# The pathway block of a first layer multiplied in single precision, from two buffers, instead of as high and low fp16 parts

## The chip, the core and the metric

The kernel runs on one core of a Trainium2 chip. The metric is the device time of one execution in microseconds (us). TensorE multiplies into PSUM; VectorE, ScalarE and GpSimd work on SBUF (the first two on PSUM as well); SyncE issues most of the DMAs. In the profile they are PE (with PEld for its weight loads), DVE, ACT, POOL and SP.

## What is computed

2048 tokens of width 256 pass a conditioning block, then a mixture of eight experts (two per token). The change lies in the conditioning block, whose core is, for each token,

```python
h = _ln(x, pw_g[pathway_ids], pw_b[pathway_ids])        # pathway
h = _ln(h, cp_g[compartment_ids], cp_b[compartment_ids])
t = _ln(x, tm_g[time_steps], tm_b[time_steps])
m = x + memory_row;  n = x + noise_row;  r = x + resource_row   # one row per batch
s = _ln(x, ms_g[scale_type], ms_b[scale_type])
w = softmax(aw)
cat = concatenate([w[0]*h, w[1]*t, w[2]*m, w[3]*n, w[4]*r, w[5]*s])   # 6 * 256 wide
c = _ln(silu(cat @ int_W1 + int_b1) @ int_W2 + int_b2, int_g, int_be)
```

`_ln` is a layer norm with gain and bias. The product with `int_W1` is the first layer. Its six blocks of 256 rows are handled apart: the three with a plain `x` are one product with the sum of their weights, the biases go into a small table that is added with one-hot rows, and three blocks with gains remain, `t`, `s` and `h`. The router, the top two experts and the experts' feed-forward layers follow.

## The kernel before

The tokens are worked on in eight groups of 256 (`NG` = 8, two tiles of 128 each). Every engine runs its own program; `groups(eng, group)` writes groups 0, 1, 6 and 7 out and runs 2 to 5 in a loop. Semaphores tie the engines together. What stands in a group's code for one engine is the order in which that engine works; a waiting instruction holds all that stand behind it on its engine. The names are in lines of the listing below.

For group g the first layer needs three products with gains, n = 0 (`t`), 1 (`s`), 2 (`h`, the pathway block):

- TensorE turns the normalized rows (`flip_tokens` for x, `flip_pathway` for h, L1278) and makes the gains by one-hot products (`gains_of`, L1271).
- ScalarE copies the turned rows out of PSUM (`turned_x`, `turned_h`, L655).
- VectorE multiplies rows and gains into `inputs` (`gained`, L985), one buffer.
- ScalarE writes their fp16 part (`input_high`, L717: blocks 0 and 1 in one step, block 2 in another), GpSimd the rest of the value, also in fp16 (`input_low`, L489, one step per block). Both parts have two buffers.
- TensorE multiplies each block as three fp16 products, high by high, high by low and low by high, for two slices k of the contraction: six products of 256 columns for each half f of the output (`first_layer`, L1306). The x block is two products in single precision (L1298), the table one (L1309).

The weights' fp16 parts are made once before the loop: ScalarE writes `w1_hi` (L694), GpSimd `w1_lo` (L539), three blocks each.

Around it, in the same group, VectorE normalizes the x rows of group g+2 (`norm_x`, L942), applies the pathway's gain and bias and takes the statistics (`pathway`, L955, L959 to L974), takes statistics of the second layer's result (`variance_x_c`, L912 to L934), and splits a piece of the first expert's weights (`split_low`, L1024). GpSimd makes reciprocal deviations (L421) and the affine end of the second layer (L497, L499, L503). GpSimd's order in group g is: L421 and L427 for x and c, L503, L497, L499, low part n=0 of g+1, L421 and L427 for h of g+2, low parts n=1 and n=2 of g+1. TensorE's is: `flip_tokens` of g+1, first half f=0, `flip_pathway` of g+1, half f=1, `flip_c`, gains of g+2, second layer (L1317, L1318), router product of g-1 (L1333).

Ahead of the loop VectorE finishes three small side networks (L865 to L875, six rows), makes one-hot rows (L1032) and the table (L1053 to L1057); GpSimd gathers pathway rows by indirect DMAs (L415) between its other steps.

Of the kernel before, what the change touches and what calls it, by code (L numbers as in the profile page):

```python
# [25 lines left out]
P = 128  # L26
B, S, D = 2, 1024, 256
# [4 lines left out]
GW = GT * P  # L32
KC = D // P
# [4 lines left out]
NS = NSLOT + 1  # L38
# [19 lines left out]
def moe_program(nc, x, x_cols, pw_table, pw_ids, id_rows, row_codes, gains, bias_t, state_t, mlp_w1, mlp_w2,  # L58
                mlp_cols, mlp_rows, int_w1, int_w2, router_t, rows, moe_w, out):
    ctx = ExitStack()  # L60
    with ctx:
# [80 lines left out]
        IN = 3 * KC * GW  # L142
        inputs = early_hi[:, 0:IN].rearrange("p (k n) -> p k n", k=3 * KC)
        in_hi = early_hi[:, IN:2 * IN].bitcast(F16).rearrange("p (b k n) -> p b k n", b=2, k=3 * KC)
        in_lo = early_hi[:, 2 * IN:3 * IN].bitcast(F16).rearrange("p (b k n) -> p b k n", b=2, k=3 * KC)
# [4 lines left out]
        area_r = early_hi[:, 0:3 * IN]  # L150
# [61 lines left out]
        w1_hi = spare_hi[:, 9 * D:12 * D].bitcast(F16).rearrange("p (i k d) -> p i k d", i=3, k=KC)  # L212
        w1_lo = spare_lo[:, 9 * D:12 * D].bitcast(F16).rearrange("p (i k d) -> p i k d", i=3, k=KC)
# [197 lines left out]
        def _(pool):  # L411
# [93 lines left out]
            def group(g):  # L505
# [15 lines left out]
                if has(g + 1):  # L521
                    input_low(g + 1, 1)
                    input_low(g + 1, 2)
# [120 lines left out]
        def _(act):  # L644
# [41 lines left out]
            for i in (1, 5, 0, 2, 3):  # L686
                if i == 2:
                    act.wait_ge(w1_more_in, 16)
                act.activation(w1[:, i], w1[:, i], ACT.Copy, scale=mix[:, 14 + i:15 + i]).then_inc(w1_scaled, 1)
                if i == 0:  # L690
                    turned_h(0)
                    act.wait_ge(w1_scaled, 3)
                    for n, block_n in enumerate((1, 5, 0)):
                        act.activation(w1_hi[:, n], w1[:, block_n], ACT.Copy).then_inc(w1_high, 1)  # L694
# [16 lines left out]
            def input_high(g, first, last):  # L711

                act.wait_ge(inputs_ready, g * 3 + last)
                if has(g - 2):
                    act.wait_ge(mid_done, g * KC - KC)
                cut = slice(first * KC, last * KC)
                act.activation(in_hi[:, ds(g & 1, 1), cut].rearrange("p a k n -> p (a k) n"), inputs[:, cut],  # L717
# [27 lines left out]
            def group(g):  # L745
# [12 lines left out]
                if has(g + 1):  # L758
                    turned_h(g + 1)
                    input_high(g + 1, 0, 2)  # L760
# [6 lines left out]
                if has(g + 1):  # L767
                    input_high(g + 1, 2, 3)
# [8 lines left out]
            input_high(0, 0, 2)  # L777
            input_high(0, 2, 3)
# [59 lines left out]
        def _(dve):  # L838
# [137 lines left out]
            def gained(g, n):  # L976
# [260 lines left out]
        def _(pe):  # L1237
# [51 lines left out]
            def first_layer(g, f):  # L1289
                cut = slice(f * P, (f + 1) * P)  # L1290
                for n in range(3):
                    if n == 2:
# [4 lines left out]
                        for k in range(KC):  # L1297
                            mm(ps_mid[:, f], w1x[:, k, cut],  # L1298
                               x_tr[:, ds(g & (NXT - 1), 1), k * GW:(k + 1) * GW].rearrange("p a n -> p (a n)"),
                               start=False, stop=False)  # L1300
                    if f == 0:
                        pe.wait_ge(in_lo_ready, g * 3 + n + 1)
# [89 lines left out]
            pe.wait_ge(w1_low, 3)  # L1392
# [192 lines left out]
```

## Time and profile before

| | us |
|---|---|
| median of 3 runs | 494.43 |
| lowest, highest | 492.49, 495.75 |
| the profiled execution | 497.02 |
| its span, first to last instruction | 495.0 |
| PE busy | 432.2 (87%) |
| PEld busy | 386.2 (78%) |
| DVE busy | 282.7 (57%) |
| POOL busy | 245.2 (50%) |
| ACT busy | 215.2 (43%) |
| first-layer products on PE (L1306), 192 of them | 35.6 |
| low parts on POOL (L489), 24 of them | 30.7 |

The profile is of one execution. The preparation takes the first 36 us, the group loop lies between about 36 and 142 us, the routing up to about 172, and the experts run from there to the end. In a row of the timeline the first number is the start of a group of like instructions, the second the time from the start of the first to the end of the last; "[2.01 <-POOL w_hi L489]" says that the engine stood idle 2.01 us before it and what ended that. A duration includes time in which an instruction that has been started is held up. The clock is that granted to TensorE, 1.00 being 2.4 GHz and 0.50 being 1.2 GHz.

### The profile page before, as it was taken

To read this page: it belongs to the slowest core of one execution; us is meant where nothing else is said; L and a number is where in the kernel's file an instruction comes from. 1 tells how busy PE (TensorE), PEld (TensorE's weight loads), DVE (VectorE), ACT (ScalarE), POOL (GpSimd) and SP (SyncE) were. 2 spreads that over 40 slices of the span, in tenths; PEclk is the share of its full clock that TensorE was granted. 3 is DMA by queue.
4 is the path that set the end of the run, shared out by engine and by line. 5 is a ranking of instruction groups with operands and counts; after the bars stand their busy time and mean duration, and the time that the engine had idled before them with its cause. 6 is when DMAs were issued, how large, how long until landed. Compare 5 with 4: busy or idle time off the path is not lost.

```text
span 495.0 us, 15171 instructions
## 1 busy us (share of the span) xinstructions
PE 432.2 (87%) x5204; PEld 386.2 (78%) x5205; DVE 282.7 (57%) x582; ACT 215.2 (43%) x361; POOL 245.2 (50%) x305
## 2 busy tenths in 40 slices
PE   2767979888997989999999999957899997999980
PEld 2345757767863789999999999957799997999970
DVE  1788888998629455555555555552256566233320
ACT  2723535555562035555555545443255545333320
POOL 4966875776856204544444544441144444434321
PEclk9989979989999799999999999988799999999995
DMA  7996251110014403355435543550416521121220
GB/s 235 353 334 236 80 205 41 42 42 23 21 44 149 154 7 104 83 160 163 116 75 161 159 121 73 160 161 14 140 32 162 157 34 34 23 33 32 31 33 11
DMA packets 18043, 52.45 MB, mean 106 GB/s; under 512 B 2822, under 2 KB 11398, under 8 KB 15916
## 3 DMA queue, kind: packets, MB, share of 16 engines
q1 hardware_dynamic: 9964, 38.49, 22.9%
q0 software_dynamic: 8048, 13.51, 13.8%
q8 instruction: 24, 0.39, 0.3%
q14 instruction: 7, 0.06, 0.0%
HBM read 45.30 MB, written 8.91 MB: 110 GB/s over the span
## 4 chain that ended last, share of the span: by engine, by line
PE 60%; issue 2%; DVE 2%; DMA 1%; ACT 1%; POOL 0%; ACTq 0%; DVEq 0%; POOLq 0%
PE bank L1439 38%; PE bank L1449 17%; PE bank L1427 2%; PE bank L1417 1%; PE bank L1249 1%; DVE area_h L1207 1%; DMA out<-area_n,idx_end 1%; PE bank L1412 1%; DVE area_h L1212 0%; POOL out L638 0%; ACT w_hi L698 0%; DVE w_lo L1024 0%; ACT area_h L800 0%; ACT area_n L809 0%; ACT area_h L794 0%
## 5 line engine op out<-in xcount | busy, mean ns | idle before, releaser
L1439 PE MATMUL bank<-area_h,w_hi 128*128 128x128 f16 x2240 | 196.0, 222 | 14.6 <-issue 7.8
L1439 PEld LDWEIGHTS bank<-area_h,w_hi 128*128 128x128 f16 x2240 | 154.4, 99 | 17.6 <-issue 14.3
L1439 PE MATMUL bank<-area_h,w_lo 128*128 128x128 f16 x1120 | 156.2, 222 | 0.0
L1449 PE MATMUL bank<-w_hi,area_h 128*128 128x256 f16 x560 | 103.2, 273 | 0.6 <-DVE area_h L1212 0.6
L800 ACT ACTIVATE area_h<-area_h 128x512 f16<-128x512 f32 x70 | 44.1, 630 | 124.4 <-DVE area_h L1207 107.2
L584 POOL DMA_INDIRECT rows_of<-c_rows,idx_next x33 | 37.0, 1121 | 108.0 <-PE bank L1427 108.0
L1439 PEld LDWEIGHTS bank<-area_h,w_lo 128*128 128x128 f16 x1120 | 87.7, 99 | 0.0
L1024 DVE SCALAR_TENSOR_TENSOR w_lo<-staged,w_hi (+1 forms) x64 | 61.0, 988 | 41.0 <-ACT w_hi L698 40.9
L1449 PE MATMUL bank<-w_lo,area_h 128*128 128x256 f16 x280 | 76.4, 273 | 0.0
L621 POOL DMA_INDIRECT out<-area_n,idx_now x33 | 52.7, 1598 | 28.2 <-DMA rows_of<-c_rows,idx_next 15.4
L1212 DVE TENSOR_TENSOR area_h<-area_h 128x512 f16<-128x512 f32 x70 | 48.1, 687 | 25.2 <-ACT area_h L800 25.2
L1207 DVE SCALAR_TENSOR_TENSOR area_h<-bank,area_h 128x512 f32<-128x512 f32 x70 | 47.9, 684 | 24.5 <-PE bank L1439 24.5
L698 ACT ACTIVATE w_hi<-staged (+1 forms) x64 | 53.0, 842 | 17.5 <-issue 17.5
L1449 PEld LDWEIGHTS bank<-w_hi,area_h 128*128 128x128 f16 x560 | 54.9, 98 | 6.6 <-DVE area_h L1212 0.9
L794 ACT ACTIVATE area_h<-bank 128x512 f32<-128x512 f32 x70 | 40.9, 584 | 41.8 <-PE bank L1439 41.8
L1104 DVE COPY area_h<-bank 128x512 f16<-128x512 f16 x36 | 15.3, 424 | 65.5 <-PE bank L1427 65.5
L1306 PE MATMUL bank<-w_hi 128*128 128x256 f16 (+1 forms) x192 | 35.6, 284 | 10.4 <-POOL w_hi L489 10.0
L489 POOL TENSOR_TENSOR w_hi<-w_hi 128x512 f16<-128x512 f32 (+1 forms) x24 | 30.7, 1299 | 5.7 <-ACT w_hi L717 5.6
L1306 PEld LDWEIGHTS bank<-w_hi 128*128 128x128 f16 x192 | 19.2, 102 | 17.3 <-issue 10.4
L421 POOL TENSOR_TENSOR rstd<-var_eps,neg_half 128x2 f32<-128x2 f32 (+1 forms) x19 | 17.7, 930 | 26.2 <-DVE neg_mean L974 17.8
L589 POOL COPY idx_next<-gather_i 128x1 int32 (+1 forms) x33 | 26.7, 808 | 7.1 <-DMA rows_of<-c_rows,idx_next 6.7
L1449 PEld LDWEIGHTS bank<-w_lo,area_h 128*128 128x128 f16 x280 | 27.5, 98 | 2.4
(199 smaller groups left out, 571.8 us busy)
## 6 DMA issues: line engine op xcount, KB each, us to landing
staged<-in_moe_w SPq DMA_DIRECT2D x16, 1536.0 KB, 7.2
c_rows<-w_lo SPq DMA_DIRECT2D x8, 256.0 KB, 2.2
area_h<-in_x SPq DMA_DIRECT2D x1, 1536.0 KB, 16.5
area_x<-in_x_cols SPq DMA_DIRECT2D x5, 256.0 KB, 2.8
w_hi<-in_mlp_w SPq DMA_DIRECT2D x1, 768.0 KB
w_lo<-in_int_w SPq DMA_DIRECT2D x1, 768.0 KB, 12.7
area_x<-in_x_cols SPq DMA_DIRECT2D x1, 768.0 KB, 15.9
w_hi<-in_id_rows SPq DMA_DIRECT2D x1, 576.0 KB, 19.2
```

What stands on the lines that cost most here:

```text
L489: pool.tensor_tensor(in_lo[:, ds(g & 1, 1), cut].rearrange("p a k n -> p (a k) n"), inputs[:, cut], in_hi[:, ds(g & 1, 1), cut].rearrange( ...
L584: pool.indirect_dma_start(rows_of[:, place, :], None, c_dram, bass.IndirectOffsetOnAxis(ap=index, axis=0))\
L621: pool.indirect_dma_start(out, bass.IndirectOffsetOnAxis(ap=idx_now[:], axis=0), y_now, None, compute_op=ALU.add).then_inc(scattered, 16)
L698: act.activation(w_hi[:, ds((q & (NBUF * NPC - 1)) * PW, PW)], staged[:, ds((q & (NPC - 1)) * PW, PW)], ACT.Copy, scale=W_SCALE).then_inc( ...
L794: act.activation(silu_g[:, h, :], ps_gate[h][:, :], ACT.Silu, scale=1.0 / W_SCALE).then_inc(silu_done, 1)
L800: act.activation(h_hi[:, h * HF:(h + 1) * HF, :], hidden[:, h, :].rearrange("p (c n) -> p c n", c=HF), ACT.Copy).then_inc(h_hi_done, 1)
L1024: v.scalar_tensor_tensor(w_lo[:, at], staged[:, ds((q & (NPC - 1)) * PW, PW)], W_SCALE, w_hi[:, at], ALU.mult, ALU.subtract).then_inc(lo_s ...
L1207: v.scalar_tensor_tensor(hidden[:, h, :], ps_up[h][:, :], H_SCALE / W_SCALE, silu_g[:, h, :], ALU.mult, ALU.mult).then_inc(hidden_done, 1)
L1212: v.tensor_tensor(h_lo[:, h * HF:(h + 1) * HF, :], hidden[:, h, :].rearrange("p (c n) -> p c n", c=HF), h_hi[:, h * HF:(h + 1) * HF, :], A ...
L1306: mm(ps_mid[:, f], w[:, n, k, cut], part, start=(n + k + i == 0), stop=False)
L1439: last = mm(ps[:, f * P:(f + 1) * P], part[:, col:col + P], rows[:, xp * KC + k, :], start=(i == 0), stop=(i == 3 * KC - 1))
L1449: last = mm(y, hid[:, f, :], w[:, at:at + D], start=(f + i == 0), stop=(f == FC - 1 and i == 2))
```

## The change

The pathway block (n=2) is no longer split. `gained` writes it in single precision into `h_in`, which has two buffers, and `first_layer` multiplies it with the weights `w1[:, 0]` in single precision, two products for each half f in the place of six in fp16. `input_high` makes one step per group, `input_low` two instead of three, and the fp16 parts of the weights cover two blocks instead of three. The counts that the semaphores are compared with follow. TensorE waits for `inputs_ready` ahead of the pathway block, and `gained` n=2 waits for the products of two groups before (`mid_done`) since it now writes the buffer that they read.

```diff
-        IN = 3 * KC * GW
+        IN = 2 * KC * GW
...
+        h_in = early_hi[:, 3 * IN:4 * IN].rearrange("p (b k n) -> p b k n", b=2, k=KC)
...
             def input_low(g, n):
-                pool.wait_ge(in_hi_ready, g * 2 + (1 if n < 2 else 2))
+                pool.wait_ge(in_hi_ready, g + 1)
...
                 if has(g + 1):
                     input_low(g + 1, 1)
-                    input_low(g + 1, 2)
...
-            for i, block_i in enumerate((1, 5, 0)):
+            for i, block_i in enumerate((1, 5)):
                 pool.wait_ge(w1_high, i + 1)
                 pool.tensor_tensor(w1_lo[:, i], w1[:, block_i], w1_hi[:, i], ALU.subtract).then_inc(w1_low, 1)
             gather_pw([8])
-            for n in range(3):
+            for n in range(2):
                 input_low(0, n)
...
-            def input_high(g, first, last):
-                act.wait_ge(inputs_ready, g * 3 + last)
+            def input_high(g):
+                act.wait_ge(inputs_ready, g * 3 + 2)
...
-                if has(g + 1):
-                    input_high(g + 1, 2, 3)
...
                 if n == 2:
                     dve.wait_ge(hturn_ready, g + 1)
-                if has(g - 1):
-                    dve.wait_ge(in_lo_ready, g * 3 + n - 2)
-                v.tensor_tensor(inputs[:, n * KC:n * KC + KC], h_turned if n == 2 else x_turned, gain_tr[n], ALU.mult)\
-                    .then_inc(inputs_ready, 1)
+                    if has(g - 2):
+                        dve.wait_ge(mid_done, g * KC - KC)
+                    v.tensor_tensor(h_in[:, ds(g & 1, 1)].rearrange("p a k n -> p (a k) n"), h_turned, gain_tr[n], ALU.mult)\
+                        .then_inc(inputs_ready, 1)
...
+                        if f == 0:
+                            pe.wait_ge(inputs_ready, g * 3 + 3)
+                        for k in range(KC):
+                            mm(ps_mid[:, f], w1[:, 0, k, cut], h_in[:, ds(g & 1, 1), k].rearrange("p a n -> p (a n)"),
+                               start=False, stop=False)
+                        continue
```

GpSimd ahead of the loop, before (L539 are the weights' low parts, L489 the low parts of group 0, L415 the gathers):

```order
L534 TENSOR_TENSOR side_rs<-side_ve,neg_half 6x1
L415 DMA area_x<-in_pw_table,pw_idx 128x512
L539 TENSOR_TENSOR w_lo<-w_lo,w_hi 128x512 x3
L415 DMA area_x<-in_pw_table,pw_idx 128x512
L489 TENSOR_TENSOR w_hi<-w_hi 128x512 x3
L545 TENSOR_TENSOR router_g<-router_sb,cols 128x16
```

The same place after the change (L416 are the gathers, L490 the low parts):

```order
L534 TENSOR_TENSOR side_rs<-side_ve,neg_half 6x1
L416 DMA area_x<-in_pw_table,pw_idx 128x512
L539 TENSOR_TENSOR w_lo<-w_lo,w_hi 128x512 x2
L416 DMA area_x<-in_pw_table,pw_idx 128x512
L490 TENSOR_TENSOR w_hi<-w_hi 128x512 x2
L545 TENSOR_TENSOR router_g<-router_sb,cols 128x16
```

One low part of the weights and one of the inputs are gone; nothing else moved.

TensorE in the first half of group 1, before, from the x block on (L1298) to the turning of the pathway rows (L1278):

```order
L1298 MATMUL bank<-area_x,w_lo 128x256 x2
L1306 MATMUL bank<-w_hi 128x256 x2
L1306 MATMUL bank<-w_hi,w_lo 128x256
L1306 MATMUL bank<-w_hi 128x256 x2
L1306 MATMUL bank<-w_hi,w_lo 128x256
L1309 MATMUL bank<-onehot,table 128x256
L1278 MATMUL bank<-ident,area_n 128x128 x4
```

And after the change (L1304 is the pathway block, L1315 the table):

```order
L1298 MATMUL bank<-area_x,w_lo 128x256 x2
L1304 MATMUL bank<-w_hi,w_lo 128x256 x2
L1315 MATMUL bank<-onehot,table 128x256
L1278 MATMUL bank<-ident,area_n 128x128 x4
```

Six products have become two, at the same place. In the loop GpSimd's order ends, after the reciprocal deviation of h, with one low part (n=1) instead of two, and ScalarE's group has one step of `input_high` instead of two.

## Rows read from the trace of the kernel before

**Rows 1.** Busy time in one stretch: start:end, length, PE, PEld, DVE, ACT, POOL, clock, DMA.
```profile
93.75:106.76 13.01, 11.00 (x85) 9.32 (x83) 12.35 (x35) 7.12 (x13) 9.95 (x10) 1.00 0.14 40
```

**Rows 2.** Timeline of group 4, first part: start, length, engine, line, operation.
```profile
94.92 2.27 POOL L489 TENSOR_TENSOR w_hi<-w_hi 128x512 f32 x2
96.05 1.17 DVE L933 TENSOR_SCALAR var_eps<-mean_var 128x2 f32<-128x2 f32 x1
96.22 0.41 PE L1306 MATMUL bank<-w_hi 128*128 x2 [2.01 <-POOL w_hi L489]
96.52 0.57 ACT L655 ACTIVATE area_n<-bank 128x512 f32<-128x512 f32 x1
98.56 0.60 PE L1278 MATMUL bank<-ident,area_n 128*128 128x128 f32 x4
99.60 0.59 ACT L655 ACTIVATE area_n<-bank 128x512 f32<-128x512 f32 x1
100.22 0.69 DVE L985 TENSOR_TENSOR w_hi<-area_n,bank 128x512 f32<-128x512 f32 x1
```

**Rows 3.** Timeline, DVE and POOL: one row near 40 us, then group 4, second part.
```profile
40.45 0.69 DVE L955 TENSOR_TENSOR area_n<-area_n,area_x 128x512 f32<-128x512 f32 x1
...
100.83 1.17 DVE L1024 SCALAR_TENSOR_TENSOR w_lo<-staged,w_hi  x1
101.26 1.69 POOL L499 TENSOR_TENSOR w_lo<-w_lo,rows_sb 128x512 f32<-128x512 f32 x1
101.92 1.57 DVE L955 TENSOR_TENSOR area_n<-area_n,area_x 128x512 f32<-128x512 f32 x1
102.91 1.61 POOL L489 TENSOR_TENSOR w_hi<-w_hi 128x512 f32 x1
103.76 1.30 DVE L959 TENSOR_TENSOR area_n<-area_n,area_x 128x512 f32<-128x512 f32 x1
```

**Rows 4.** Timeline of TensorE's blocks, group 2 and group 4, and DVE's wait in group 2.
```profile
69.79 1.91 PE L1298 MATMUL bank<-area_x,w_lo 128*128 x4
71.50 0.63 PE L1306 MATMUL bank<-w_hi 128*128 x2
72.78 0.42 PE L1309 MATMUL bank<-onehot,table 96*128 x1
74.72 0.69 DVE L985 TENSOR_TENSOR w_hi<-area_n,bank 128x512 f32<-128x512 f32 x1 [2.24 <-ACT area_n L655]
...
96.89 1.05 PE L1298 MATMUL bank<-area_x,w_lo 128*128 x4
97.79 0.38 PE L1306 MATMUL bank<-w_hi 128*128 x2
98.44 0.28 PE L1309 MATMUL bank<-onehot,table 96*128 x1
```

**Rows 5.** Timeline of DVE, POOL and PE ahead of the loop and in group 0.
```profile
24.91 4.36 DVE L874 TENSOR_TENSOR w_lo<-w_lo 6x256 f32<-6x256 f32 x1
25.62 3.38 POOL L539 TENSOR_TENSOR w_lo<-w_lo,w_hi 128x512 f16<-128x512 f32 x3
36.81 1.20 POOL L489 TENSOR_TENSOR w_hi<-w_hi 128x512 f16<-128x512 f32 x1
36.92 1.24 DVE L942 TENSOR_SCALAR area_n<-area_h,mean_var,rstd 128x256 f32<-128x256 f32 x1
40.27 0.28 PE L1309 MATMUL bank<-onehot,table 96*128 96x256 bf16 x1 [1.02 <-DVE table L1057]
47.23 0.79 DVE L942 TENSOR_SCALAR area_n<-area_h,mean_var,rstd 128x256 f32<-128x256 f32 x2 [0.38 <-POOL rstd L421]
```

**Rows 6.** Waits from 36 to 140 (total, times, longest); PE's end of loop; DVE there.
```profile
PE bank L1306 <- POOL w_hi L489: 10.0, 7, 3.3
122.77:141.55 18.78, 17.80 (x128) 1.00 0.08 29
141.75 0.76 DVE L917 BATCH_NORM_STATS2 stats<-bank 128x6 f32<-128x256 f32 x2 [6.52 <-PE bank L1318]
```

More of the change, by code:

```diff
@@ L140, in moe_program @@
         gains3 = early(2 * D)[0:ROWS].bitcast(BF16)
-        IN = 3 * KC * GW
-        inputs = early_hi[:, 0:IN].rearrange("p (k n) -> p k n", k=3 * KC)
-        in_hi = early_hi[:, IN:2 * IN].bitcast(F16).rearrange("p (b k n) -> p b k n", b=2, k=3 * KC)
-        in_lo = early_hi[:, 2 * IN:3 * IN].bitcast(F16).rearrange("p (b k n) -> p b k n", b=2, k=3 * KC)
+        IN = 2 * KC * GW
+        inputs = early_hi[:, 0:IN].rearrange("p (k n) -> p k n", k=2 * KC)
+        in_hi = early_hi[:, IN:2 * IN].bitcast(F16).rearrange("p (b k n) -> p b k n", b=2, k=2 * KC)
+        in_lo = early_hi[:, 2 * IN:3 * IN].bitcast(F16).rearrange("p (b k n) -> p b k n", b=2, k=2 * KC)
+        h_in = early_hi[:, 3 * IN:4 * IN].rearrange("p (b k n) -> p b k n", b=2, k=KC)
         c_t = early_hi[:, EW - KC * GW:].rearrange("p (k n) -> p k n", k=KC)
         bias_sb = early_hi[:, EW - KC * GW - 6 * KC * ROWS:EW - KC * GW].rearrange("p (i k r) -> p i k r", i=6, k=KC)
-        area_r = early_hi[:, 0:3 * IN]
+        area_r = early_hi[:, 0:NA * (P + 4 * NS) // 2]
         col_hot = area_r[:, 0:NA * P // 2].bitcast(F16).rearrange("p (r a) -> p r a", r=P)
@@ L210, in moe_program @@
         side_y = spare_lo[0:SB, 3 * D:4 * D]
[L212 to L213 removed]
+        w1_hi = spare_hi[:, 9 * D:11 * D].bitcast(F16).rearrange("p (i k d) -> p i k d", i=2, k=KC)
+        w1_lo = spare_lo[:, 9 * D:11 * D].bitcast(F16).rearrange("p (i k d) -> p i k d", i=2, k=KC)
         gain_f = spare_lo[0:ROWS, 4 * D:8 * D]
@@ L692, in _ @@
                     act.wait_ge(w1_scaled, 3)
-                    for n, block_n in enumerate((1, 5, 0)):
+                    for n, block_n in enumerate((1, 5)):
                         act.activation(w1_hi[:, n], w1[:, block_n], ACT.Copy).then_inc(w1_high, 1)
@@ L709, in norm_c @@
                                    scale=rstd[:, 1, j:j + 1]).then_inc(cn_ready, 1)
-            def input_high(g, first, last):
-                act.wait_ge(inputs_ready, g * 3 + last)
+            def input_high(g):
+                act.wait_ge(inputs_ready, g * 3 + 2)
                 if has(g - 2):
                     act.wait_ge(mid_done, g * KC - KC)
-                cut = slice(first * KC, last * KC)
-                act.activation(in_hi[:, ds(g & 1, 1), cut].rearrange("p a k n -> p (a k) n"), inputs[:, cut],
+                act.activation(in_hi[:, ds(g & 1, 1)].rearrange("p a k n -> p (a k) n"), inputs,
                                ACT.Copy).then_inc(in_hi_ready, 1)
@@ L759, in group @@
                     turned_h(g + 1)
-                    input_high(g + 1, 0, 2)
+                    input_high(g + 1)
                 else:
@@ L775, in group @@
                     split_high(g)
-            input_high(0, 0, 2)
-            input_high(0, 2, 3)
+            input_high(0)
             turned_x(1)
@@ L982, in gained @@
                     dve.wait_ge(hturn_ready, g + 1)
-                if has(g - 1):
-                    dve.wait_ge(in_lo_ready, g * 3 + n - 2)
-                v.tensor_tensor(inputs[:, n * KC:n * KC + KC], h_turned if n == 2 else x_turned, gain_tr[n], ALU.mult)\
-                    .then_inc(inputs_ready, 1)
+                    if has(g - 2):
+                        dve.wait_ge(mid_done, g * KC - KC)
+                    v.tensor_tensor(h_in[:, ds(g & 1, 1)].rearrange("p a k n -> p (a k) n"), h_turned, gain_tr[n], ALU.mult)\
+                        .then_inc(inputs_ready, 1)
+                else:
+                    if has(g - 1):
+                        dve.wait_ge(in_lo_ready, g * 2 + n - 1)
+                    v.tensor_tensor(inputs[:, n * KC:n * KC + KC], x_turned, gain_tr[n], ALU.mult).then_inc(inputs_ready, 1)
             def take_logits(g):
@@ L1391, in _ @@
             pe.wait_ge(w1_ready, 1)
-            pe.wait_ge(w1_low, 3)
+            pe.wait_ge(w1_low, 2)
             groups(pe, group)
```

2 lines of the change are left out of this document (1 added, 1 removed).

## The prediction

> **What bounds the kernel now.** I read the times by stretch first, then the timeline of one group in the middle of the group loop, engine by engine, and then the two ends of the loop.
>
> Only the part before about 142 us can change: the routing and the expert loop behind it keep every instruction, so they move as a block with the moment at which VectorE gets the last second-layer result [rows 6]. In the group loop one group takes 13.01 us, of which VectorE is busy 12.35, TensorE 11.00 and GpSimd 9.95 [rows 1]. No engine fills it alone. The group is closed by a circle [rows 2]: VectorE ends the statistics of `pathway` (L974, from 93.75, where the stretch of rows 1 begins), GpSimd makes the reciprocal deviation and then the low part n=1 (the first of the L489 pair, to about 96.05), TensorE waits 2.01 us for it and resumes at 96.22, does block n=1, the x block, the pathway block n=2, and turns the next rows (L1278, to 99.16); ScalarE copies them out (to 100.19), VectorE multiplies them at 100.22 (`gained` n=2), and then does `split_low` and `pathway` up to the next L974.
>
> The second thing to see is that VectorE's busy time holds waits. L955 takes 0.69 us where GpSimd is quiet and 1.57 in this group; it ends at 103.49, about 0.54 after GpSimd's L499 ended, and GpSimd's next operation, the low part at 102.91, then takes 1.61 [rows 3]. The tiny L933 takes 1.17 and ends at 97.22, with the second low part of the pair (96.05 to 97.19) [rows 2]. The two engines take turns: one stands while the other runs.
>
> **The change, term by term.** Per group GpSimd loses one low part, ScalarE one copy, and TensorE trades six fp16 multiplications per half f for two in single precision. VectorE keeps its count.
>
> *Price of the TensorE block.* A single-precision block of the same shape is there: the x block, from 96.89 to the next start at 97.79, 0.90 us; the fp16 block runs from 97.79 to 98.44, 0.65. So +0.25 per half, 16 halves, 4.0 us if all of it lay on the path. At the lower clock (1.2 GHz) the same blocks take 1.71 (69.79 to 71.50) and 1.28 (71.50 to 72.78): +0.43 [rows 4].
>
> *Before the loop.* Here three low parts of the weights (L539) become two. VectorE's L874 asks at 24.91 and ends at 29.27, 0.27 after the third L539 ended (29.00) [rows 5]: it waited through all three. With two it ends one L539 earlier, 3.38 / 3 = 1.13 us, and everything behind it on VectorE, the one-hot rows, TensorE's gains and `gained`, moves with it. I take **-1.13**; the other end is 0, if it is not the third that holds it. (A loss has no way in: nothing is added here.) A second place: the second half of `norm_x` (L942) asks at 36.92 and takes 1.24, ending 0.15 after the third input low part (36.81 to 38.01); a pair without such a neighbour takes 0.79, so 0.40 each [rows 5]. Without the third low part: **-0.84**, between 0 and -0.84. The table chain and `pathway` of group 1 follow on VectorE, and TensorE in group 0 waits 1.02 us for that table, which covers the 0.25 of its first half.
>
> The Trainium skill, "SBUF — State Buffer", section "Who interferes with whom", says that a VectorE operation with two SBUF inputs and a GpSimd operation that reads SBUF exclude each other, and that the first to issue holds the port for its whole instruction. L955 agrees with it, being held by one operation; L874 does not, being held by three in a row [rows 3, 5]. By the rule L874 would slip in after the operation running when it asked, so dropping the third would bring nothing there, and the sum would be 1.13 us worse (494.4 against 493.3); I go by the row.
>
> *Groups 0 and 1.* VectorE's L955 and L959 are held there by the first two low parts or by other GpSimd work, not by the third, so I take 0. TensorE's extra 0.25s fall into its waits for the low parts, 10.0 us in seven waits over the loop [rows 6].
>
> *Group 2* runs at the lower clock, and `gained` n=2 stands idle 2.24 us until 74.72 for TensorE's turning [rows 4]. The pathway block of the first half lies before that: **+0.43**. The other end: if TensorE is back at 2.4 GHz there, the 2.24 go.
>
> *Groups 3 to 5*, worked out on group 4. The second low part of the pair is gone, so L933 ends near 96.2, 1.0 sooner. That is worth little: the next VectorE step that matters, `gained` n=0, needs ScalarE's copy, ready at 97.09 (96.52 + 0.57), against L933's old end at 97.22, and two short steps in between; about 0.2 is left [rows 2]. TensorE still resumes at 96.22 and now turns the rows 0.25 later (99.41); ScalarE had been held by its own work until 99.60 and starts at 99.45 instead; `gained` n=2 starts near 100.08, against 100.22. GpSimd, freed a microsecond earlier, now starts L499 near 100.4 instead of 101.26. If that is ahead of L1024 (asked near 100.7), L1024 and then L955 each wait for a GpSimd operation, L955 ends near 104.0 instead of 103.49, but L959, which was held 0.6, runs free and ends near 104.9 instead of 105.06. If L1024 comes first, L959 ends near 104.75. So -0.15 to -0.3; I take -0.2, three groups, **-0.6**. The bounds are a whole low part (-1.13 each) and +0.25 each, if the turning is what ends last.
>
> The new wait, of TensorE for `inputs_ready` at the pathway block, finds `gained` n=2 done a whole group earlier; queued behind it would be the table block and the turning. The wait of `gained` n=2 for `mid_done` is for a group two back. Both cost nothing by the same distance (about 13 us).
>
> *Groups 6 and 7* have no further rows to prepare. From 122.77, where it has the low part n=1 of group 6, to the end of the second layer at 141.55 TensorE is busy 17.80 of 18.78 us, and VectorE waits 6.52 us for it at 141.75 [rows 6]. Four halves of 0.25 lie on that path: **+1.0** (+1.72 at the lower clock).
>
> Sum: -1.13 - 0.84 + 0.43 - 0.6 + 1.0 = **-1.14 us**. The profiled execution took 497.02 us (span 495.0), so 495.9 there; it lies 2.6 above the median 494.43 of the runs shown, and on the median the forecast is **493.3 us**.
>
> **Rivals.**
> *Faster: the gain holds in each group.* For it speaks that L933's wait is 1.0 us and that TensorE's wait shrinks (2.01 before; by 0.25 twice and the shorter group), so that its clock need not fall in group 2. Against it, ScalarE's copy at 97.09. It gives -1.97 for the prologue, -2.24 for group 2, -1.13 three times, +1.0: -6.6, 487.8 us. Part of it (the clock alone) gives -3.8, 490.6. Chance 0.15.
> *No change: the prologue gives only its second place.* L874 would be held, past its first GpSimd neighbour, by something other than the third L539. For it speaks that L955 is held by one GpSimd operation alone [rows 3]; against it, that L874 ends when the third has ended, to 0.27 us. Without the 1.13 the sum is -0.01: 494.4 us. Chance 0.22. The rule of the skill's page above comes out here.
> *Slower: VectorE is passed over twice in a row.* L874 shows that a waiting VectorE operation can be held through several GpSimd operations when they follow each other without a gap; if the new order puts L499 and the low part n=0 back to back ahead of L1024 or L955, each such case costs one more low part, 1.13. In the five groups 1 to 5 that is +5.65, in all 5.65 - 1.97 + 0.43 + 1.0 = +5.1, 499.5 us. Against it, L499 and the low part are back to back already and L955 got in between. It decides from five cases on. Chance 0.10, of which 0.06 is over 1%.
> That the change does not do what it says can be left out: the order of instructions shows the two single-precision products and the missing low parts.
>
> **How the numbers follow.** Forecast 0.53 (its own range, from -2.5 to +1: 492 to 495.5). About 1% is what a measurement of this kernel can tell from no change, so faster by over 1% means below 489.5, which only the faster rival reaches: 0.12. Slower by over 1% is above 499.4: 0.06. Within: 0.82. The range is 489.6 to 496.8. Its upper end takes the unknown costs at their bad bounds: L874 at 0 (+1.13), groups 3 to 5 at +0.25 each (+1.35), the last halves at the lower clock (+0.72), together 496.5, and 0.3 for what runs differ by (492.49 to 495.75 before). Its lower end takes in the clock's part of the faster rival (490.6) and a microsecond of its groups, and leaves out the rest of it and the slower rival, less than 0.2 together.
>
> **What would show it.** Right: L874 ending near 28.1 and the first L974 of the loop about 2 us sooner; L933 at 0.2 us; group 4 at 12.8 us with TensorE's wait near 1.3; the last second layer 1.1 us sooner than 141.55. Wrong: L874 still ending at 29.3; groups 3 to 5 changing by more than 0.6 us either way; the lower clock in other groups than 2 and 5; or a pathway block of the first layer taking other than 0.9 us.

## The result and the profile after

The changed kernel takes 491.76 us (median of 20 runs, 486.47 to 498.42) against 495.14 us (20 runs, 492.44 to 500.46). The ratio is 0.9913, with a 95% interval from 0.9889 to 0.9936: 0.87% or 4.3 us faster, 3.2 to 5.5 us by the interval. (Runs over 1.5% above the fastest of their kernel are left out of the ratio, so it is not the quotient of the two medians; the profiled execution after, at 493.78 us, lies just above that line, and a second one, e0 below, which does not, has nearly the same lengths.) That is faster, within 1%, and inside the range; the forecast was 493.3, a gain of 1.1 us.

The profiled execution after takes 493.78 us, span 490.7 (before 497.02 and 495.0). In the lines of the changed kernel L870 is the old L874, L981 and L986 are `gained` n=2 and n=0, 1 (old L985), L929 the old L933, L938 `norm_x`, L951, L955 and L970 are `pathway` (old L955, L959, L974), L490 the low part of an input, L500 the end of the second layer on GpSimd (old L499), L1304 the pathway block, L1312 the fp16 products (old L1306), L913 the second layer's statistics (old L917).

Timeline ahead of the loop, VectorE, GpSimd and TensorE together (start, length, engine, line, operation, idle time before it); it answers to [rows 5]:

```profile
24.77 3.26 DVE L870 TENSOR_TENSOR w_lo<-w_lo 6x256 f32<-6x256 f32 x1
25.47 2.27 POOL L539 TENSOR_TENSOR w_lo<-w_lo,w_hi 128x512 f16<-128x512 f32 x2
28.53 0.28 PE L1262 MATMUL bank<-ident,w_lo 6*128 6x6 f32 x2 [2.12 <-DVE w_lo L871]
28.93 0.95 PE L1271 MATMUL bank<-onehot,w_lo 96*128 96x256 bf16 x6
32.37 2.71 POOL L490 TENSOR_TENSOR w_hi<-w_hi 128x512 f16<-128x512 f32 x2 [3.37 <-ACT w_hi L716]
33.99 1.56 DVE L938 TENSOR_SCALAR area_n<-area_h,mean_var,rstd 128x256 f32<-128x256 f32 x2
40.49 0.16 DVE L970 TENSOR_SCALAR neg_mean<-mean_var 128x2 f32<-128x2 f32 x1
```

L870 still waits through everything that GpSimd has there, now two subtractions (25.47 to 27.74) and not three, and ends at 28.03. The `norm_x` pair is 0.84 shorter. TensorE, which waited 3.30 us ahead of this place before and then made the gains in 1.46 us, waits 2.12 and makes them in 0.95. Here is that place in the kernel before, not shown so far:

```profile
29.78 0.28 PE L1262 MATMUL bank<-ident,w_lo 6*128 6x6 f32 x2 [3.30 <-DVE w_lo L875]
30.18 1.46 PE L1271 MATMUL bank<-onehot,w_lo 96*128 96x256 bf16 x6
```

The first pathway statistics of the loop (L970) are 2.79 us sooner (43.28 before).

Group 4 after (92.17 to 104.65), busy time by stretch in the columns of [rows 1], then the steps that answer to [rows 2, 3] and the blocks that answer to [rows 4]:

```profile
92.17:104.65 12.48, 11.50 (x82) 9.73 (x82) 10.74 (x35) 6.60 (x12) 8.16 (x9) 1.00 0.15 42
```

```profile
93.35 1.15 POOL L490 TENSOR_TENSOR w_hi<-w_hi 128x512 f32 x1
94.47 0.17 DVE L929 TENSOR_SCALAR var_eps<-mean_var 128x2 f32<-128x2 f32 x1
94.64 0.40 PE L1312 MATMUL bank<-w_hi 128*128 x2 [0.98 <-POOL w_hi L490]
95.32 1.07 PE L1298 MATMUL bank<-area_x,w_lo 128*128 x4
95.74 1.29 DVE L986 TENSOR_TENSOR w_hi<-area_n,bank 128x512 f32<-128x512 f32 x2 [0.92 <-ACT area_n L655]
96.22 1.03 PE L1304 MATMUL bank<-w_hi,w_lo 128*128 x4
97.08 0.28 PE L1315 MATMUL bank<-onehot,table 96*128 x1
98.52 1.08 POOL L500 TENSOR_TENSOR w_lo<-w_lo,rows_sb 128x512 f32<-128x512 f32 x1
98.75 0.69 DVE L981 TENSOR_TENSOR w_hi<-area_n,bank 128x512 f32 x1 [0.16 <-issue]
99.36 1.06 DVE L1024 SCALAR_TENSOR_TENSOR w_lo<-staged,w_hi  x1
99.78 1.66 POOL L490 TENSOR_TENSOR w_hi<-w_hi 128x512 f32 x1 [0.17 <-issue]
100.35 1.64 DVE L951 TENSOR_TENSOR area_n<-area_n,area_x 128x512 f32<-128x512 f32 x1
102.26 0.69 DVE L955 TENSOR_TENSOR area_n<-area_n,area_x 128x512 f32<-128x512 f32 x1
```

L929's stall is gone, and as forecast ScalarE's copy takes its place: `gained` n=0 (L986) now stands idle 0.92 us for it. What is new is further down: one step of `pathway` is still held (L951, 1.64), but the other, L955, takes 0.69 and not 1.30. It starts 10.09 us after the group's start (old L959: 10.01), so all of the group's 0.53 us is gained there. The pathway block takes 0.86 us (96.22 to 97.08).

At the end of the loop, the wait that answers to [rows 6] is 6.94 us in place of 6.52; the statistics behind it come 2.43 us sooner:

```profile
139.32 0.76 DVE L913 BATCH_NORM_STATS2 stats<-bank 128x6 f32<-128x256 f32 x2 [6.94 <-PE bank L1324]
```

Last, groups 2 and 3 by stretch. TensorE's granted clock goes to 0.50, the lower level (1.2 GHz), in group 2, within a wait of 3.24 us and behind it; in group 3, behind a wait of 1.22 us, it is 0.61 on average over 4.40 us:

```profile
63.31:65.80 2.49, 0.01 (x1) 0.01 (x1) 2.48 (x14) 1.22 (x3) 2.03 (x3) 0.57 0.99 368
65.80:70.50 4.70, 4.70 (x15) 3.52 (x16) 2.88 (x6) 2.51 (x5) 4.28 (x5) 0.50 0.30 113
...
78.17:80.60 2.43, 1.25 (x11) 0.91 (x11) 2.07 (x12) 1.18 (x3) 2.01 (x3) 1.00 0.00 0
80.60:85.00 4.40, 4.36 (x17) 3.42 (x18) 3.16 (x7) 2.59 (x5) 3.82 (x5) 0.61 0.13 46
```

Before, group 3 had no such stretch, and group 5 had one.

### The profile page after: what moved, and what is told of

Read it like the earlier page. It is cut to its first block, busy times and chain, and to the rows that moved or that the text cites. A ratio compares the mean times of both kernels' runs of the same rounds, so it can differ in the third digit from the quotient of the medians.

```text
span 490.7 us, 15062 instructions
## 1 busy us (share of the span) xinstructions
PE 433.8 (88%) x5172; PEld 388.2 (79%) x5173; DVE 275.7 (56%) x582; ACT 207.9 (42%) x352; POOL 232.6 (47%) x296
## 3 DMA queue, kind: packets, MB, share of 16 engines
q0 software_dynamic: 8048, 13.51, 14.2%
## 4 chain that ended last, share of the span: by engine, by line
PE 61%; issue 3%; DVE 1%; DMA 1%; POOL 0%; ACT 0%; POOLq 0%; ACTq 0%; DVEq 0%
PE bank L1445 39%; PE bank L1455 18%; PE bank L1433 2%; PE bank L1423 1%; PE bank L1249 1%; DMA out<-area_n,idx_end 1%; PE bank L1418 1%; DVE area_h L1207 0%; POOL out L638 0%; DVE area_h L1212 0%; ACT area_h L796 0%; ACT area_n L805 0%; DVE scatter_i L1196 0%; DVE slot_gate L1199 0%; DVE slot_gate L1198 0%
## 5 line engine op out<-in xcount | busy, mean ns | idle before, releaser
L1445 PEld LDWEIGHTS bank<-area_h,w_hi 128*128 128x128 f16 x2240 | 154.8, 99 | 15.2 <-issue 11.8
L1024 DVE SCALAR_TENSOR_TENSOR w_lo<-staged,w_hi (+1 forms) x64 | 60.6, 984 | 40.9 <-ACT w_hi L698 40.9
L698 ACT ACTIVATE w_hi<-staged (+1 forms) x64 | 50.7, 835 | 17.3 <-issue 17.3
L1104 DVE COPY area_h<-bank 128x512 f16<-128x512 f16 x36 | 15.3, 424 | 65.7 <-PE bank L1433 65.7
L1312 PE MATMUL bank<-w_hi 128*128 128x256 f16 (+1 forms) x128 | 23.3, 281 | 8.4 <-POOL w_hi L490 8.4
L490 POOL TENSOR_TENSOR w_hi<-w_hi 128x512 f16<-128x512 f32 (+1 forms) x16 | 22.2, 1392 | 8.2 <-ACT w_hi L716 7.9
L615 POOL COPY area_n<-area_n 128x256 f32 (+1 forms) x33 | 13.3, 404 | 26.3 <-ACT area_n L805 26.3
```

The costliest lines, as they stand in the source:

```text
L698: act.activation(w_hi[:, ds((q & (NBUF * NPC - 1)) * PW, PW)], staged[:, ds((q & (NPC - 1)) * PW, PW)], ACT.Copy, scale=W_SCALE).then_inc( ...
L1024: v.scalar_tensor_tensor(w_lo[:, at], staged[:, ds((q & (NPC - 1)) * PW, PW)], W_SCALE, w_hi[:, at], ALU.mult, ALU.subtract).then_inc(lo_s ...
L1312: mm(ps_mid[:, f], w[:, n, k, cut], part, start=(n + k + i == 0), stop=False)
L1445: last = mm(ps[:, f * P:(f + 1) * P], part[:, col:col + P], rows[:, xp * KC + k, :], start=(i == 0), stop=(i == 3 * KC - 1))
```

## The experiments

The start of the work varies between executions (GpSimd's first weight part starts between 24.11 and 26.03 us), and the times of one kernel spread by 4 us and more, so effects of 1 us are read from one profiled execution of each kernel, from one instruction to another. The table has, in us: **A**, from the start of GpSimd's first weight part (L539) to the first pathway statistics of the loop (old L974); the lengths of groups 2 to 5, from one such statistics to the next; **B**, from the last of them to the last statistics of the second layer (old L917); **C**, from VectorE's copy of the routing's counts (L1130) to the end of the span, where no kernel changes an instruction; and the ratio of times to the kernel before, measured beside it.

| kernel | A | 2 | 3 | 4 | 5 | B | C | ratio (95%) |
|---|---|---|---|---|---|---|---|---|
| before | 17.66 | 14.68 | 13.02 | 13.01 | 13.63 | 21.36 | 343.9 | 1 |
| after | 15.02 | 14.86 | 14.00 | 12.48 | 12.46 | 22.21 | 342.1 | 0.9913 (0.9889 to 0.9936) |
| e0 after again | 14.98 | 15.05 | 14.06 | 12.49 | 12.47 | 22.19 | 342.5 | 0.9875 (0.9817 to 0.9934) |
| e1 third weight part | 15.55 | 15.34 | 12.54 | 12.48 | 12.47 | 22.21 | 341.0 | 0.9855 (0.9801 to 0.9909) |
| e2 third input part | 15.48 | 14.71 | 12.55 | 12.48 | 12.47 | 22.20 | 342.1 | 0.9891 (0.9832 to 0.9949) |
| e3 third part in groups | 15.53 | 14.12 | 13.07 | 13.92 | 13.08 | 22.21 | 342.7 | 0.9931 (0.9892 to 0.9969) |
| e4 fp16 products | 14.53 | 14.76 | 12.55 | 12.48 | 12.46 | 21.37 | | |
| e5 idle products | 14.44 | 12.70 | 12.56 | 12.47 | 12.47 | 22.20 | 338.4 | 0.9795 (0.9734 to 0.9855) |
| e6 copy first | 14.90 | 14.25 | 12.71 | 12.64 | 12.62 | 22.20 | 341.9 | 0.9959 (0.9919 to 1.0000) |
| e7 both | 14.45 | 12.85 | 12.71 | 12.64 | 12.62 | 22.19 | 340.1 | 0.9797 (0.9746 to 0.9848) |
| s1 before, idle products | 17.67 | 12.97 | 13.01 | 13.02 | 13.01 | 23.04 | 343.4 | 0.9977 (0.9941 to 1.0012) |
| s2 = e5 again | 14.89 | 12.71 | 12.55 | 12.48 | 12.47 | 22.20 | 336.6 | 0.9783 (0.9729 to 0.9836) |
| s3 all parts back | 16.58 | 15.41 | 13.09 | 13.09 | 13.09 | 22.19 | 343.2 | 0.9969 (0.9931 to 1.0007) |
| s4 low parts together | 14.44 | 11.85 | 12.19 | 12.14 | 12.12 | 19.77 | 340.9 | 0.9713 (0.9656 to 0.9770) |

A has two base values, and that has to be seen first. In some executions VectorE's steps for the side networks come a little sooner against GpSimd's subtractions, and the multiplication L870 runs free (0.41 us); then the addition behind it (L871) is held in its place and A is 14.44 to 14.53 (e4, e5, e7, s4). In the others L870 is held and A is 14.9 to 15.0 (after, e0, e6, s2). e1, e2 and s3 are of the first sort; before, s1 and e3 of the second. In e3, whose work ahead of the loop is that of the changed kernel, A is another 0.5 longer, since TensorE makes the gains in 1.46 us there, at the lower clock.

**e0, the changed kernel once more.**

> The changed kernel once more, nothing edited, as the base of the runs beside it. Mechanism theory (the gain is in the prologue, 2.8 us by the first statistics of the loop at 40.49, and the rest varies between executions): the first pathway statistics of the loop stand at 40.5 within 0.3 again, groups 0 and 1 take 10.1 and 12.7 us again, and the ratio to the kernel before is 0.991 within 0.003. Rival, clock theory (the gain is a draw of fewer or shorter stretches at the lower TensorE clock): the stretches of group 2 and group 3 move to other groups, and the time moves with them by 1 to 3 us.

A is 14.98 (15.02), groups 2 and 3 are long again, groups 4 and 5 are not; the ratio's interval holds 0.991. The gain ahead of the loop and in the steady groups repeats, and so does the long group 3; no stretch moved to another group. The stretch at the lower clock in group 3 came in both executions of this kernel, but not in those of e1, e2, e4 and e6, whose TensorE waits there as long (1.21, 1.22, 1.42 and 1.21 us).

**e1, the third weight part back.** The edit adds one subtraction, into a spare place:

```diff
-            for i, block_i in enumerate((1, 5)):
+            for i, block_i in enumerate((1, 5, 5)):
```

> The changed kernel with a third weight low part on GpSimd put back behind the two in the prologue, into a spare place; nothing else. Mechanism theory: the 6x256 addition of VectorE is held by three subtractions again and ends near 29.2 in place of 28.03, the first gain multiply starts 1.2 to 1.8 us later than 29.91, the first pathway statistics of the loop stand at 41.6 to 42.3 in place of 40.49, and the time is 1.2 to 1.8 us above the changed kernel's. Rival, loop theory (the gain is made by GpSimd's and VectorE's work in the groups): the addition ends later but the loop's statistics and the time stay within 0.4 us. Rival, port rule (the addition waits for one GpSimd instruction at a time): it still ends at 28.0.

In this execution the addition (L872 here) is the one that is held:

```profile
24.56 3.92 DVE L872 TENSOR_TENSOR w_lo<-w_lo 6x256 f32<-6x256 f32 x1
24.82 3.37 POOL L540 TENSOR_TENSOR w_lo<-w_lo,w_hi 128x512 f16<-128x512 f32 x3
```

The same sort with two subtractions (e2):

```profile
25.22 2.82 DVE L877 TENSOR_TENSOR w_lo<-w_lo 6x256 f32<-6x256 f32 x1
25.47 2.27 POOL L544 TENSOR_TENSOR w_lo<-w_lo,w_hi 128x512 f16<-128x512 f32 x2
```

3.92 against 2.82: the third part costs 1.10 us, and A is 15.55 against 14.44 to 14.53 in its sort. (The statistics stand at 40.37, not at 41.6 to 42.3, since this execution began sooner.) The port rule is out, and so, by A, is the rival in which the loop's statistics do not move. The time (0.9855; 0.9875 for e0 beside it) does not show the 1.1 us; its interval is 1% wide.

**e2, the third input part back ahead of the loop.**

```diff
             for n in range(2):
                 input_low(0, n)
+            extra_low()
```

> The changed kernel with a third input low part on GpSimd put back in the prologue alone, behind group 0's two, from constant operands of the same shape into a spare place. Mechanism theory: the second half of the token normalisation that runs beside it takes 0.8 us longer (the pair 1.56 becomes about 2.4), the first pathway statistics of the loop stand at 41.3 in place of 40.49, and the time is 0.8 us above the changed kernel's. Rival (the place is covered by TensorE's table products at the lower clock): the pair is longer but the statistics stay within 0.3 us of 40.49 and the time is that of the changed kernel.

```profile
33.43 2.40 DVE L944 TENSOR_SCALAR area_n<-area_h,mean_var,rstd 128x256 f32<-128x256 f32 x2
34.48 1.20 POOL L497 TENSOR_TENSOR w_hi<-area_h,w_hi 128x512 f16<-128x512 f32 x1
```

The `norm_x` pair takes 2.40 in place of 1.56, 0.84 as forecast. A is 15.48, 1.0 above its sort: 0.84 from the pair and about 0.2 from the table steps behind it (2.28 us from the pair's end to `pathway`, 2.10 in e5). As with e1, the time does not resolve it.

**e3, a third low part in every group.**

```diff
                     input_low(g + 1, 1)
+                    extra_low()
```

> The changed kernel with a third low part on GpSimd put back in every group behind the second, from constant operands of the same shape into a spare place; prologue untouched. By the working of the prediction (0.2 us per group) groups 3 to 5 take 0.2 us more each and the time is 0.6 us above the changed kernel's; by the trace of the change (a steady group of 12.48 in place of 13.01) they take 0.5 more each and the time is 1.5 to 2.5 us above. The variance addition of the c rows takes 1.0 to 1.2 us again in place of 0.17. Rival, prologue theory in its pure form (the groups have no part in the gain): 12.5 us a group and no change of time, with the stall taken out of the 0.92 us that VectorE waits for ScalarE's copy.

Group 3 of it (78.42 to 91.49), the two stalls that the change had taken away:

```profile
80.78 1.10 DVE L935 TENSOR_SCALAR var_eps<-mean_var 128x2 f32<-128x2 f32 x1
...
86.65 1.58 DVE L957 TENSOR_TENSOR area_n<-area_n,area_x 128x512 f32<-128x512 f32 x1
...
88.50 1.29 DVE L961 TENSOR_TENSOR area_n<-area_n,area_x 128x512 f32<-128x512 f32 x1
```

Groups 3 and 5 take 13.07 and 13.08, 0.6 more than without it; group 4 drew a stretch at the lower clock (13.92). `pathway` is held twice again (1.58, 1.29). So the third low part costs a steady group 0.55 to 0.6 us, not 0.2, and it does so by holding the second step of `pathway`: that step starts 10.08 us after the group's start (10.09 without the part) and takes 1.29 in place of 0.69. Against e0 beside it the time is longer by 0.0056 of before, 2.8 us, but the two intervals overlap.

**e4, the products alone.** In each half f the two products in single precision become six in fp16, on the parts of another block ("four" in the text below counts both halves, "six" one):

```diff
-mm(ps_mid[:, f], w1[:, 0, k, cut], h_in[:, ...], start=False, stop=False)
+for wx, part in ((w1_hi, hi), (w1_hi, lo), (w1_lo, hi)):
+    mm(ps_mid[:, f], wx[:, 0, k, cut], part, start=False, stop=False)
```

> The changed kernel with the four single-precision products of the pathway block replaced by six fp16 products on the parts of the first block, so the pathway block is left out of the sum; all waits and all work of the other engines stay. It prices the products alone. Mechanism theory (0.90 against 0.65 us a half at the full clock, on the path in the last two groups and in stretches at the lower clock): groups 6 and 7 shorter by 0.5 us each, group 2 by 0.4, the steady groups by 0 to 0.2 each, in all 1.2 to 2.0 us below the changed kernel. Rival (TensorE is never late enough for it): within 0.4 us of the changed kernel.

The pathway block is missing from the sum, so the result is another one. With other logits the tokens are routed otherwise, so the expert stage and the time (501.56 us) can't be compared; what stands ahead of the routing can. B is 21.37, 0.84 less, so the products cost 0.21 for each of the four halves there. The steady groups are what they are with single precision (12.48, 12.46): TensorE's wait for the low part takes up the difference (1.57 and 1.52 in groups 4 and 5; 0.98 and 1.08 in the changed kernel). In group 2 (14.76) nothing shows against 14.7 to 15.3 in after, e0, e1 and e2, whose group 2 is the same, so the 0.4 us expected there was not seen.

**e5, idle products in TensorE's wait.**

```diff
+if n == 1:
+    for _ in range(7 if not isinstance(g, int) else 26 if g == 2 else 0):
+        mm(bank[4][:, 0:2 * P], ones16[:], ones16[:, None, :].to_broadcast([P, 2, P]), start=True, stop=True)
 pe.wait_ge(in_lo_ready, g * 2 + n + 1)
```

> The changed kernel with idle products on TensorE ahead of its wait for the second input's low part: 26 of 128x256 in group 2 (where it waited 3.24 us) and 7 in each of groups 3 to 5 (waits of 1.0 to 1.2 us); group 2 of TensorE is written out for that. Clock theory (the length of group 2 and of group 3, 14.86 and 14.00 against 12.48 us, is the lower clock that follows a wait): groups 2 and 3 take 12.5 us each, no stretch at the lower clock is left behind 60 us, and the time is 3 to 4 us below the changed kernel. Rival (the lower clock there hides behind VectorE, or the wait is not what lowers it): groups 2 and 3 keep 14 us and more, and the time stays or rises by up to 1 us for the added products.

Groups 2 and 3 by stretch:

```profile
62.24:74.94 12.70, 12.06 (x87) 10.28 (x85) 11.03 (x35) 6.60 (x12) 8.29 (x9) 1.00 0.53 194
74.94:87.50 12.56, 11.89 (x85) 10.08 (x84) 10.89 (x36) 6.63 (x12) 8.24 (x9) 1.00 0.15 42
```

The clock stays at 1.00 and the groups take 12.70 and 12.56: the lower clock had cost 2.2 us in group 2 and 1.4 in group 3. The time is 0.9795 of before, and 0.9783 when measured again (s2). That is 5.8 us below the changed kernel's ratio, more than the 3 to 4 expected: C is 3.7 us shorter as well.

**e6, the copy of the turned tokens first.** ScalarE's `turned_x(g + 2)` ahead of `norm_h(g + 2)`, where it had opened the next group.

> The changed kernel with ScalarE's copy of the turned tokens moved from the start of a group to the end of the group before, ahead of the pathway normalisation and of the copy of c. It tests what is late next in a steady group once the 1.0 us stall is gone: VectorE now waits 0.92 us for this copy. If that copy sets the group, the wait falls under 0.2 and a steady group takes 11.6 to 12.0 us in place of 12.48: 2 to 4 us below the changed kernel. Rival (another stall takes its place: the shared work with GpSimd, or the pathway copy, which then waits for TensorE's flip): 12.3 to 12.6 us a group and no change of time.

Group 4 of it, VectorE:

```profile
92.98 1.28 DVE L985 TENSOR_TENSOR w_hi<-area_n,bank 128x512 f32<-128x512 f32 x2
...
96.86 0.69 DVE L980 TENSOR_TENSOR w_hi<-area_n,bank 128x512 f32 x1 [1.10 <-ACT area_n L655]
97.47 1.22 DVE L1023 SCALAR_TENSOR_TENSOR w_lo<-staged,w_hi  x1
```

`gained` n=0 no longer waits, and n=2 waits 1.10 us for the pathway copy, which waits for TensorE. The group is not shorter (12.64). The 0.92 us had been slack: the rival holds. The time is not shorter either (0.9959).

**e7, both edits.**

> The two edits of the runs before together: idle products ahead of TensorE's wait in groups 2 to 5, and the copy of the turned tokens first. If both causes are separate, their gains add: 5 to 7 us below the changed kernel. Rival (the shorter circle leaves TensorE no wait to fill, so the idle products push the first layer back): less than the better of the two alone.

The time lies in the 5 to 7 us below the changed kernel, but it is no better than e5's alone (0.9797, groups of 12.62 to 12.85): the gains do not add.

**s1 and s2, both kernels with the waits of groups 2 to 5 filled.** The kernel before and the changed one, with idle products (16 in each of groups 3 to 5 of before).

> The kernel before with idle products ahead of TensorE's wait for the second low part: 26 of 128x256 in group 2, 16 in each of groups 3 to 5 (waits of 2.0 us there). It takes the draw of stretches at the lower clock out of the groups of before. Clock theory: groups 2 to 5 take 13.0 us each (before 14.68, 13.02, 13.01, 13.63), and the time is 2 to 2.5 us below the kernel before. Beside the changed kernel with idle products (the next run) it then prices the change without that draw: prologue 2.65 us, groups 2 to 5 0.55 each, the end +0.85, so 4.0 us between the two. Rival (the gain of the change was partly a draw): 2 us or less between the two. The other rival (the gain is larger than its parts, from work behind the groups): 6 us.

> The changed kernel with idle products in groups 2 to 5 once more, on the chip of the run beside it. Groups 2 to 5 of 12.7, 12.6, 12.5 and 12.5 us, the last statistics of the second layer 22.2 us behind the last pathway statistics, 4.0 us below the run beside it by the sum of the parts; 2 us or 6 us by its rivals.

Groups 2 to 5 take 52.0 us before and 50.2 after, A 17.67 and 14.89. In s1 the stretch at the lower clock came back behind the last filled wait, in group 6, after a wait of 1.94 us:

```profile
118.41:120.80 2.39, 0.45 (x6) 0.16 (x3) 2.15 (x9) 1.13 (x3) 2.07 (x4) 1.00 0.00 0
120.80:126.00 5.20, 5.20 (x29) 4.14 (x30) 1.40 (x4) 3.31 (x7) 4.87 (x6) 0.67 0.15 50
```

so B is 23.04 and the time hardly fell (0.9977, where 2 to 2.5 us were expected). Between the two traces lie 2.78 + 1.80 + 0.84 = 5.4 us up to the routing's counts. Without s1's own stretch in B, 1.7 us, that is 3.7, near the 4.0 of the parts. But the ratios differ by 0.0194, 9.6 us, and the two profiled spans by 12.6, of which C is 6.8 (343.4 and 336.6). Neither 4.0 nor 6 was met, as C was not foreseen. The clock may be a part of it: over the 25 us behind the counts it is 0.86 in s1 and 1.00 in s2. So this pair does not price the change free of the clock.

**s3, all parts back.** e1, e2 and e3 in one kernel, so that of the change the products are left, and ScalarE's missing step of `input_high`, which no run puts back.

> The changed kernel with all three sets of low parts put back at once (the weight part and the input part of the prologue, the input part of every group), so that the changed products alone are left of the change. If the parts add: from GpSimd's first weight part to the first pathway statistics of the loop 17.1 to 17.7 us (before 17.66, the change 15.0), steady groups of 13.0 to 13.1, the end 22.2 in place of 21.36, and a time 0.85 us above the kernel before, whose execution without it has the cheaper products. Rival (the arrangement of the operands or the instructions themselves, not the three low parts, made the gain): the time stays 2 us and more below the kernel before.

A is 16.58, 2.1 above its sort: the two parts add (1.10 and 1.0). It is below the 17.1 to 17.7 expected, as this execution is of the first sort and makes the gains at the full clock. Steady groups take 13.09, against 13.01 before, so ScalarE's missing step gains nothing that shows; B is 22.19. The time is within 0.7% of before; the 0.85 us above it (1.0017) was not seen and lies just outside the interval, which reaches 3.4 us below it. So the rival falls by the lengths and not by the time.

**s4, a faster kernel.** The copy first, as in e6, and on GpSimd

```diff
+                if has(g + 1):
+                    input_low(g + 1, 1)
                 if has(g + 2) and not opening:
                     rstd_h(g + 2)
-                if has(g + 1):
-                    input_low(g + 1, 1)
```

> The changed kernel with the copy of the turned tokens first on ScalarE (as in the run e6, where VectorE's wait moved to the pathway copy, 1.1 us) and on GpSimd the second input low part ahead of the pathway's reciprocal root, beside the first; no idle products. Mechanism theory: TensorE no longer waits for the second part, so there is no stretch at the lower clock in groups 2 and 3, the pathway copy comes 1 us sooner, and against that VectorE's addition beside it is held for a second subtraction (0.69 becomes 1.3): 12.0 to 12.3 us a group, 5 to 7 us below the changed kernel. Rival (VectorE's hold and GpSimd's later root take it all back): 12.6 us a group and more, and only the clock's 2 to 4 us are left.

Groups 2 to 4 by stretch, and TensorE's one wait for a low part in group 4:

```profile
60.39:72.24 11.85, 11.85 (x84) 9.87 (x81) 10.90 (x35) 6.73 (x12) 9.39 (x9) 1.00 0.48 167
72.24:84.43 12.19, 11.69 (x81) 9.53 (x78) 11.13 (x35) 6.62 (x12) 9.36 (x9) 1.00 0.14 43
84.43:96.57 12.14, 11.65 (x81) 9.54 (x78) 11.15 (x36) 6.62 (x12) 9.36 (x9) 1.00 0.15 43
```

```profile
95.98 0.40 PE L1311 MATMUL bank<-w_hi 128*128 x2 [0.21 <-POOL w_hi L490]
```

TensorE hardly waits, its clock stays up with no idle products, and B is 2.4 us shorter too. The time is 483.03 us, 0.9713 of before: the fastest kernel here, though its interval overlaps those of e5, e7 and s2, and 9.9 us below the changed kernel's ratio, more than the 5 to 7 expected. VectorE's second step is held for 1.29 us, as expected. The new order of GpSimd was not run without the copy first; the copy alone gained no time (e6).

## Why the prediction was right, and where it was off

The time was in the range and of the forecast class, but the gain is about four times the 1.14 us of the sum. The range's lower end had been set by the clock's part of the faster rival (490.6), which did not come, so that the time lies in it is partly luck. Term by term:

- **The third weight part, -1.13.** Measured -1.10 (e1). L874, now L870, ended at 28.03; near 28.1 was forecast. The rival in which only the second place gives something falls: a VectorE operation that started 0.7 us ahead of two or three GpSimd subtractions in a row, while GpSimd was issuing a gather (24.42 to 25.45), got through after all of them (3.26 and 4.36 us), not after one. The Trainium skill, "SBUF — State Buffer", section "Who interferes with whom", has whichever of the two engines issues first hold the shared port for its whole instruction. By that rule L870 would have got in after one operation at most; here the trace does not agree, and the measurement decides, while L951 in the loop is held by one (1.64 us), as the rule has it. Why the two places differ was not tried.
- **The third input part, -0.84.** Measured -0.84 on the pair, -1.0 with what follows (e2).
- **Not foreseen ahead of the loop: about -0.5, not shown to be the change's.** TensorE waits 2.12 us and not 3.30 ahead of the gains, and they run at the full clock (0.95 us; 1.46 before). Added to the two terms it gives A's 2.64. But it depends on the execution: behind 2.1 to 2.2 us the gains took 0.83 to 0.95 us in six (after, e0, e1, e6, s2, s3; e1 and s3 with three weight parts) and 1.46 in one (e3, with two), and behind 3.2 to 3.3 us 1.46 in both (before, s1). The shorter wait may favour the full clock; these traces do not settle it.
- **Groups 0 and 1 at 0.** Right: 10.10 and 12.72 us, against 10.11 and 12.66.
- **Group 2, +0.43.** Not resolved: 14.86 against 14.68, and 14.7 to 15.3 among executions that differ in nothing there (after, e0, e1, e2). e4 shows no gain from the cheaper products.
- **Groups 3 to 5, -0.2 each: the term that was mis-sized.** A steady group gained 0.53 (12.48 against 13.01); putting the part back costs 0.6 (e3, s3). The failed step is the one on `pathway`, in which L1024 and then L955 each wait for a GpSimd operation. By it only 0.2 us of gain was left. Counted from the group's start, GpSimd's last step on c (L499, L500 after) began at 6.35 us (7.51 before; 6.65 was forecast), so it was nearly over when L1024 asked; `pathway`'s first step ended at 9.82 us (9.74 before; 10.25 was forecast) and the second ran free, 0.69 us in place of 1.30. The step on L933 was right: its 1.0 us is not a gain, and by e6 not even the 0.92 us idle that it left is one.
- **The last two groups, +1.0.** Measured +0.85 (e4, B): a half costs 0.21, since the block took 0.86 and not 0.90.
- **The clock.** "The lower clock in other groups than 2 and 5" was to show the prediction wrong, and it did come in group 3 of the changed kernel twice, for 1.4 to 1.5 us. With that, group 3 is 0.98 us longer and group 5, which had such a stretch before, 1.17 shorter, both past the 0.6 that was to show the prediction wrong. Kernels with the same work in the groups (e1, e2) had none in group 3, so it looks like a draw. That the change frees group 2 of it, a part of the faster rival, did not happen.

The sum, redone without the draws of the clock: -1.10 - 1.0 - 3 x 0.55 + 0.85 = -2.9 us, or -3.4 with the 0.5 of the gains. The measured 3.2 to 5.5 holds the second and just misses the first. The rest of the 4.3, 0.9 to 1.4, is **open**: C was 1.8 us shorter in the changed kernel's trace, with equal code. C ranges from 336.6 to 343.9 us over these traces, mostly, but not always, shorter where the routing came sooner. The clock behind the counts does not explain this one (0.86 before and 0.80 after, over 25 us). Part of C lies in TensorE's waits among the experts, 15.2 us in the kernel before, 14.2 after and 10.8 in s2 (from 170 us on); the one of 5.4 us in the kernel before is for expert weights that VectorE splits (L1024). These stretches of the kernel before and of s2, the same distance behind the counts, show it (TensorE busy 22.52 and 25.55 of 30 us, clock 0.78 and 0.83):

```profile
331.08:361.08 30.00, 22.52 (x274) 21.63 (x275) 9.16 (x14) 7.55 (x13) 6.67 (x9) 0.78 0.27 70
```

```profile
324.99:354.99 30.00, 25.55 (x331) 24.14 (x329) 10.35 (x16) 9.93 (x17) 7.89 (x10) 0.83 0.29 75
```

What makes these waits longer or shorter was not tried.

The slower rival falls: no group is longer but by the clock. The no-change rival falls with e1. Of the faster one, a gain in each group is half right (0.53 to 0.6, not 1.13).

## What to carry to other kernels

An operation that is taken off an engine pays where another engine is held by it, so cost it at each such place, and ask of every hold whether the operation lasts through one neighbour or through a whole run of them. A stall that ends ahead of someone else's late result is slack; look at the last stall in the group, not the longest. Where TensorE waits in a loop, price the lower clock that can follow the wait: here it cost 1.4 to 2.2 us a group, more than the change gave to any group, and moving the producer of what it waits for, together with ScalarE's copy (s4), was worth more than the change itself.

## What was not expected of the hardware

- VectorE's 6x256 operation was held through two and through three GpSimd subtractions in a row (2.82 and 3.92 us, 3.26 and 4.36 us), while 128x512 operations in the loop were held by one (1.57 to 1.64 us).
- The same wait of TensorE does not always lower its clock: behind 1.21 to 1.22 us in group 3 it fell in two executions (after, e0) and stayed up in five (e1, e2, e3, e6, s3); in the kernel before it stayed up behind 2.01 us in group 4 and fell behind 2.05 us in group 5. With a wait of 3.2 to 3.3 us in group 2 it fell each time that the wait was not filled.
- With the waits of groups 2 to 5 filled in the kernel before (s1, one execution) the fall came in group 6, behind a wait of 1.94 us.
